# Reordering the opening of the last stage of a four-layer graph kernel, with both product banks in turn from its first pair

## What was changed

Sweep 5's last row: `comb` on PE, and the three first masks (`look`) and `fin_a` on DVE, are now entered on the last pair of the sweep, behind the sum of the accumulators (before, the masks ran ahead of that sum, and `comb` three pairs later). The rest of the chain moves up by one to four pairs, except `s_hi` and `s_lo`. Second-chunk products take the two banks in turn from the first pair; the transposition `tp` and the product `l3w` of that row take turns of the same rotation. The root and scaling of output rows 0 to 5 move one row earlier, and row 6 has a root of its own. On PE, `weigh` is split by chunk, and the first chunk of pair u-1 is weighed ahead of the rank products of pair u.

```diff
         else:
             due("PE", c - 2, "tpx", k, r)
             due("ACT", c, "tx", k, r)
             due("DVE", c, "sum", k, r)
-            due("PE", c + 3, "comb", k, r)
-            due("DVE", c + 5, "fin_a", k, r)
-            due("ACT", c + 5, "relu", k, r)
-            due("DVE", c + 6, "length", k, r)
-            due("ACT", c + 6, "root", k, r)
-            due("DVE", c + 7, "fin_b1", k, r)
-            due("DVE", c + 8, "fin_b2", k, r)
-            due("ACT", c + 8, "square", k, r)
-            due("DVE", c + 9, "fin_b3", k, r)
-            due("ACT", c + 9, "root", k, r)
-            due("DVE", c + 10, "fin_c", k, r)
-            due("PE", c + 11, "tp", k, r)
-            due("ACT", c + 11, "keep_x", k, r)
-            due("ACT", c + 12, "tt", k, r)
-            due("PE", c + 13, "l3w", k, r)
+            due("DVE", c, "look", 6, 0)
+            due("DVE", c, "look", 6, 1)
+            due("DVE", c, "fin_a", k, r)
+            due("DVE", c, "look", 6, 2)
+            due("PE", c, "comb", k, r)
+            due("ACT", c + 1, "relu", k, r)
+            due("DVE", c + 2, "length", k, r)
+            due("ACT", c + 3, "root", k, r)
+            due("DVE", c + 4, "fin_b1", k, r)
+            due("DVE", c + 5, "fin_b2", k, r)
+            due("ACT", c + 6, "square", k, r)
+            due("DVE", c + 7, "fin_b3", k, r)
+            due("ACT", c + 8, "root", k, r)
+            due("DVE", c + 9, "fin_c", k, r)
+            due("PE", c + 10, "tp", k, r)
+            due("ACT", c + 10, "keep_x", k, r)
+            due("ACT", c + 11, "tt", k, r)
+            due("PE", c + 12, "l3w", k, r)
             due("ACT", c + 13, "s_hi", k, r)
             due("DVE", c + 14, "s_lo", k, r)
...
     c = n_pairs + (NB - 1) * NPR - 1
-    due("DVE", c + 11, "out_var", 6, NB - 1)
-    due("ACT", c + 9, "out_root", 6, NB - 1)
-    for I in range(NB - 1):
-        due("DVE", c + 14 + 2 * I, "out_scale", 6, I)
+    due("DVE", c + 10, "out_var", 6, NB - 2)
+    due("ACT", c + 12, "out_root", 6, NB - 2)
+    due("DVE", c + 14, "out_scale", 6, NB - 2)
+    due("DVE", c + 10 - NPR, "out_var", 6, NB - 3)
+    due("ACT", c + 12 - NPR, "out_root", 6, NB - 3)
+    for I in range(NB - 2):
+        due("DVE", c + 14 - NPR + 3 * I, "out_scale", 6, I)
     due("DVE", n_all - 3, "out_z", 6, NB - 1)
...
-    psf_from = max(c for c in at_c["DVE"] for step, k, r in at_c["DVE"][c] if step == "s_lo") + 1 - n_pairs
...
-            turn = 0 if u + 1 < psf_from else 1 - turn
...
+    bank_users = [("comb", 0), ("second", 0)]
+    for u in range(NB * NPR):
+        if u + 1 < NB * NPR and chunks_of(u + 1) == 2:
+            bank_users.append(("second", u + 1))
+        bank_users += [(step, r) for step, k, r in at_c["PE"].get(n_pairs + u, ()) if step in ("tp", "l3w", "rows")]
+    bank_users.append(("rows", NB - 1))
+    second_bank = {user: (n + 1) % 2 for n, user in enumerate(bank_users)}
+    bank_before = {user: bank_users[n - 2] if n > 1 else None for n, user in enumerate(bank_users)}
...
             for u in range(NB * NPR):
                 pe.wait_ge(mask_done, u + 1)
+                if u:
+                    weigh(u - 1, 0)
                 if u % NPR:
                     pe.wait_ge(carry_done, seconds_to(u))
                 if chunks_of(u) == 2:
                     second_rest(u)
                 first(u)
-                if u:
-                    weigh(u - 1)
+                if u and chunks_of(u - 1) == 2:
+                    weigh(u - 1, 1)
                 if u + 1 < NB * NPR and chunks_of(u + 1) == 2:
                     second_own(u + 1)
                 for args in steps("PE", n_pairs + u):
                     step(*args)
-            weigh(NB * NPR - 1)
+            weigh(NB * NPR - 1, 0)
             rows_out(NB - 1)
```

More of the change, by code:

```diff
@@ L437, in s_slot, with by_chunks, support_bank, scaled_rows @@
         return S_top[:] if m == 0 else S[:, G - m, :]
-    psf_from = max(c for c in at_c["DVE"] for step, k, r in at_c["DVE"][c] if step == "s_lo") + 1 - n_pairs
[L441 to L446, removed]
-            turn = 0 if u + 1 < psf_from else 1 - turn
-            second_bank[user], bank_before[user] = turn, last_in.get(turn)
-            last_in[turn] = user
-    second_bank["rows", NB - 1], bank_before["rows", NB - 1] = 1 - turn, last_in[1 - turn]
+    bank_users = [("comb", 0), ("second", 0)]
[6 more added lines that the diff above has]
+    bank_before = {user: bank_users[n - 2] if n > 1 else None for n, user in enumerate(bank_users)}
+    def by_chunks(bank):
+        return bank.rearrange("p (q n) -> p q n", q=Q)
+    def support_bank(r):
+        return by_chunks(second_banks[second_bank["l3w", r]]) if r == NB - 1 else PSF
+    def scaled_rows(r):
+        return slice(0, (NB - 2) * Q) if r == NB - 3 else gs(r)
     with nc.Block() as block:
@@ L602, in step @@
                     act.wait_ge(tp_done, tps["tp", k, r])
-                    src = PSF_flat if (k, r) == (5, NB - 1) else PST
+                    src = second_banks[second_bank["tp", r]] if (k, r) == (5, NB - 1) else PST
                     if k == 1:
@@ L618, in step @@
                     act.wait_ge(w_done, NB + r + 1)
-                    top = G - Q * r
+                    top, SU = G - Q * r, support_bank(r)
                     if r == 0:
-                        nc.scalar.activation(S_top[:, 0:D], PSF[:, Q - 1, 0:D], ACT.Copy, scale=SCALE).then_inc(shi_done, 1)
+                        nc.scalar.activation(S_top[:, 0:D], SU[:, Q - 1, 0:D], ACT.Copy, scale=SCALE).then_inc(shi_done, 1)
                     if r == NB - 1:
-                        nc.scalar.activation(S[:, 0, 0:D], PSF[:, 0, D:2 * D], ACT.Copy, scale=SCALE).then_inc(shi_done, 1)
+                        nc.scalar.activation(S[:, 0, 0:D], SU[:, 0, D:2 * D], ACT.Copy, scale=SCALE).then_inc(shi_done, 1)
                     n = Q - 1 if r == 0 else Q
-                    nc.scalar.activation(S[:, top - Q + 1:top - Q + 1 + n, 0:D], PSF[:, 0:n, 0:D], ACT.Copy,
+                    nc.scalar.activation(S[:, top - Q + 1:top - Q + 1 + n, 0:D], SU[:, 0:n, 0:D], ACT.Copy,
                                          scale=SCALE).then_inc(shi_done, 1)
@@ L643, in step @@
                 elif what == "out_root":
-                    out_root(slice(0, r * Q))
+                    out_root(scaled_rows(r))
             high_part(0)
@@ L809, in step @@
                 g = gs(I)
-                if what == "consts":
+                if what == "look":
+                    mask(r)
+                elif what == "consts":
                     consts()
@@ L904, in step @@
                 elif what == "s_lo":
-                    top, n = G - Q * r, Q - 1 if r == 0 else Q
+                    top, n, SU = G - Q * r, Q - 1 if r == 0 else Q, support_bank(r)
                     dve.wait_ge(shi_done, r + 2 + (r == NB - 1))
                     if r == 0:
-                        link(stt(S_top[:, D:2 * D], PSF[:, Q - 1, 0:D], SCALE, S_top[:, 0:D].bitcast(f32), ALU.mult,
+                        link(stt(S_top[:, D:2 * D], SU[:, Q - 1, 0:D], SCALE, S_top[:, 0:D].bitcast(f32), ALU.mult,
                                  ALU.subtract))
                     if r == NB - 1:
-                        link(stt(S[:, 0, D:2 * D], PSF[:, 0, D:2 * D], SCALE, S[:, 0, 0:D].bitcast(f32), ALU.mult,
+                        link(stt(S[:, 0, D:2 * D], SU[:, 0, D:2 * D], SCALE, S[:, 0, 0:D].bitcast(f32), ALU.mult,
                                  ALU.subtract))
                     part = slice(top - Q + 1, top - Q + 1 + n)
-                    stt(S[:, part, D:2 * D], PSF[:, 0:n, 0:D], SCALE, S[:, part, 0:D].bitcast(f32), ALU.mult,
+                    stt(S[:, part, D:2 * D], SU[:, 0:n, 0:D], SCALE, S[:, part, 0:D].bitcast(f32), ALU.mult,
                         ALU.subtract).then_inc(s_done, 1)
@@ L925, in step @@
                 elif what == "out_var":
-                    out_var(slice(0, r * Q))
+                    out_var(scaled_rows(r))
                 elif what == "out_scale":
-                    if r == 0:
-                        done = slice(0, (NB - 1) * Q)
+                    if r in (0, NB - 2):
+                        done = scaled_rows(r or NB - 3)
                         rooted()
@@ L963, in _ @@
                         split_lo(c)
-                    if c == n_pairs - 1:
-                        for u in range(LOOK):
-                            mask(u)
                 else:
@@ L1139, in step @@
                     if (k, r) == (5, NB - 1):
-                        pe.wait_ge(psf_free, psf_put["comb", k, r])
-                        transpose(PSF_flat, xr).then_inc(tp_done, 1)
+                        bank_free(("tp", r))
+                        transpose(second_banks[second_bank["tp", r]], xr).then_inc(tp_done, 1)
                     else:
@@ L1152, in step @@
                     else:
+                        SU = support_bank(r)
+                        if r == NB - 1:
```

(28 more changed lines are left out.)

## The program it belongs to

```python
# x: 8192 x 64, adj: 8192 x 8192 float32, about 0.2% nonzero plus the diagonal
x = layernorm(x + L0(x, adj))     # a tanh net, and adj @ (x B^T) - rowsum(adj) * (x B^T)
x = layernorm(x + L1(x, adj))     # three products with adj (Chebyshev)
x = layernorm(x + L2(x, adj))     # adj @ x, two weights, relu, rows divided by their length
def L3(input, adj, weight, bias):
    support = input @ weight
    mask = (adj != 0).astype(support.dtype)
    rank = cumsum(mask, axis=1)
    deg = rank[:, -1:]
    k = minimum(deg, 100.0)
    pos = rank - (deg - k)
    w = mask * where(pos > 0, 0.5 ** (k - pos), 0.0)
    return w @ support + bias
x = layernorm(x + L3(x, adj))
```

## Baseline

| | before |
|---|---|
| median of 3 | 2907.8 us (2906.5 to 2908.22) |
| profiled execution | 2913.75 us, span 2910.8 us |
| PE matmul busy | 2767.7 us (95%) |
| DVE busy | 1974.7 us (68%) |
| ACT busy | 1655.1 us (57%) |
| HBM traffic over the span | 395 GB/s |
| mask, L737, 264 times | 313.2 us, 1188 ns each |
| carry from ACC and from PSF, L742 | 135 and 121 times, 1207 and 1206 ns each |
| exponential from ACC and from PSF, L534 | 399 and 121 times, 1115 and 1113 ns each |

### Profiler output for the unedited kernel

One profiled execution on the slowest core, in us unless ns is written; L12 is line 12 of the kernel. 1 busy time (PEld: TensorE's weight loads), 2 busy tenths in 40 slices (PEclk: granted clock), 3 DMA queues, 4 the chain that ended last, 5 costly groups with the idle time before them and its releaser, 6 DMA issues.

```text
span 2910.8 us, 33477 instructions
## 1 busy us (share of the span) xinstructions
PE 2767.7 (95%) x12834; PEld 1739.6 (60%) x12834; DVE 1974.7 (68%) x1982; ACT 1655.1 (57%) x1676; POOL 15.6 (1%) x31
## 2 busy tenths in 40 slices
PE   8999999999999999999999999999886999999997
PEld 3446566775678875788847888543333455455544
DVE  2125366875788876889848899532114799999997
ACT  1125355663567754677725777311004788888887
POOL 0000000000000000000000000000000000000000
PEclk9999999999999999999999999999998999999999
DMA  9999999999999999999999999999998899999996
GB/s 358 415 421 396 398 405 421 404 411 393 421 408 368 376 384 422 419 381 376 377 409 404 384 376 376 398 421 421 421 421 341 325 411 420 421 420 421 420 421 249
DMA packets 160077, 1152.25 MB, mean 396 GB/s; under 512 B 18144, under 2 KB 18384, under 8 KB 20656
## 3 DMA queue, kind: packets, MB, share of 16 engines
q1 hardware_dynamic: 158464, 1147.21, 97.4%
q0 software_dynamic: 1088, 2.48, 0.2%
q10 hardware_dynamic: 368, 0.43, 0.0%
HBM read 1147.95 MB, written 2.10 MB: 395 GB/s over the span
## 4 chain that ended last, share of the span: by engine, by line
PE 76%; DMA 15%; DVE 3%; ACT 3%; issue 2%; SPq 0%; DVEq 0%; ACTq 0%
PE ACC L1041 27%; DMA raw<-in_at 15%; PE ACC L1048 13%; PE ACC L1029 13%; PE ACC L1183 7%; PE PST L1216 7%; PE PSF L1183 3%; ACT Wf L534 2%; DVE M L742 1%; DVE lo L729 1%; PE PSF L1128 1%; DVE M L737 1%; PE PSF L1132 1%; DMA raw<-in_at_tail 1%; PE PSF L1151 1%
## 5 line engine op out<-in xcount | busy, mean ns | idle before, releaser
L729 DVE TENSOR_TENSOR lo<-raw,hi 128x1024 fp32r<-128x1024 f32 x896 | 1048.0, 1220 | 293.3 <-ACT hi L521 288.8
L521 ACT CAST hi<-raw 128x1024 fp32r<-128x1024 f32 x896 | 896.9, 1049 | 496.7 <-issue 253.4
L1041 PE MATMUL ACC<-hi,T 128*128 128x512 f32 x3584 | 892.2, 391 | 12.7 <-ACT hi L521 8.6
L1041 PEld LDWEIGHTS ACC<-hi,T 128*128 128x128 f32 x3584 | 669.4, 188 | 172.9 <-issue 32.9
L1029 PE MATMUL ACC<-raw,XF 128*64 128x512 f32 x2816 | 646.9, 600 | 44.0 <-DMA raw<-in_at 41.6
L534 ACT ACTIVATE Wf<-ACC,w_bias 128x1024 fp32r<-128x1024 f32 x399 | 436.8, 1115 | 105.4 <-PE ACC L1183 84.1
L1048 PE MATMUL ACC<-lo,T 128*128 128x512 f32 x1792 | 483.7, 391 | 2.0 <-DVE lo L729 1.4
L1029 PEld LDWEIGHTS ACC<-raw,XF 128*64 128x64 f32 x2816 | 187.7, 137 | 440.1 <-issue 334.4
L1048 PEld LDWEIGHTS ACC<-lo,T 128*128 128x128 f32 x1792 | 335.2, 188 | 77.7 <-DVE lo L729 9.0
L1216 PE MATMUL PST<-Wf,S 128*128 128x512 f32 x1024 | 336.8, 449 | 0.6 <-ACT Wf L534 0.3
L737 DVE TENSOR_SCALAR M<-raw 128x2048 bf16<-128x2048 f32 (+1 forms) x264 | 313.2, 1188 | 25.1 <-DMA raw<-in_at_tail 25.1
(11 more groups left out here) (177 smaller groups left out, 1085.6 us busy)
## 6 DMA issues: line engine op xcount, KB each, us to landing
raw<-in_at SPq DMA_DIRECT2D x832, 1024.0 KB, 8.9
raw<-in_at_tail SPq DMA_DIRECT2D x256, 1024.0 KB, 10.6
raw<-in_at_tail SPq DMA_DIRECT2D x8, 512.0 KB, 10.0
SV<-in_x_cols SPq DMA_DIRECT2D x8, 256.0 KB, 18.9
out<-O POOLq DMA_DIRECT2D x7, 256.0 KB, 6.5
out<-O ACTq DMA_DIRECT2D x1, 256.0 KB, 2.0
w_sb<-in_w POOLq DMA_DIRECT2D x3, 64.0 KB, 8.4
bias<-in_bias_rows ACTq DMA_DIRECT2D x1, 128.0 KB, 9.3
```

Source lines behind the costliest of these rows:

```text
L521: nc.scalar.copy(hi[:, n % NH, s], raw[:, c % NR, s]).then_inc(hi_done, 1)
L729: tt(lo[:, c % NR, s], raw[:, c % NR, s], hi[:, n % NH, s].bitcast(f32), ALU.subtract).then_inc(lo_done, 1)
L1041: ins = mm(acc[:, part], w, hi[:, n % NH, s, part], start=p.opens and s == 0 and i == 0, stop=False)
```

## On the chip

The kernel now needs 5.0% more time.

The changed kernel took 3051.07 us (median of 4, 3049.69 to 3051.93) against 2907.15 us for the kernel before, measured beside it. The ratio is 1.0495, with a 95% interval of 1.0477 to 1.0513: 144 us slower, where 21 us faster had been forecast. The profiled execution took 3051.93 us, its span is 3050.0 us, and its mean granted clock is 0.991, as in the profile of the kernel before, so the clock is not where the time went. That profile, at 2913.75 us, lies 6 us above the median of its kernel, so differences of profiled spans and of medians differ by some microseconds.

A forecast was written before the change was run, and what follows sets the result against it. It took full DMA reads (421 GB/s, floor 648 us) as the limit, PE and DVE nearly equal, and idle reads as the main gain. Opening 18 plus scalings 3 made 21 us saved: 2887 us, range 2873 to 2901.

The forecast's parts named there:

- something that fills a wait of PE: Last stage, PE: the first chunk of the previous pair, weighed ahead of the rank products, fills a wait; given nothing.
- The opening: Start of the last stage, 2220 to 2300 us: earlier accumulator sum and chain, alternating banks win back 18 of 23 us idle DMA.
- TensorE's clock recovering earlier: Start of the last stage: PE's granted clock, 0.66 to 0.87 there, should recover earlier; no separate time given.
- Six scalings moved out of the last row: End of the last stage: the last row loses six output scalings to the row before, worth 3 us.
- Two limits nearly equal in the middle of the stage: From 2600 to 2800 us: DMA full at 421 GB/s, PE busy 190.94 and DVE 189.26 of 200 us.
- The rival for slower: Last stage: weighing ahead of the carried product delays 256 loops by 0.22 us, 56 us in all, 2943 us; slower: chance 0.08.

## Review

### Why the prediction was wrong

The main cause is one wait. The first chunk of pair u-1 was to be weighed ahead of the rank products of pair u, and the prediction gave that nothing, as something that fills a wait of PE. That is the step that failed. There was hardly a wait to fill, as PE was busy 190.94 of 200 us in the middle of the stage, and the move made a new one. The weighing needs the exponential of the chunk whose ranks PE's product `first` had only just written. Standing ahead of the next pair's two products on PE, `second_rest` and `first`, it holds both back until that exponential is done, and the exponential after it needs the second of them. So the stage turns in a loop of weighing 0.70, two products of 0.45, exponential 1.12 and 0.16 us of hand-over: 2.88 us a pair, where PE before ran 2.27 us a pair without a gap. `first` had waited for that exponential before too, as it writes the one bank that the exponential reads. But then only `first` and the exponential stood in the loop, 0.45 + 1.12 us and a hand-over, by estimate 1.7 us, and the other matmuls of a pair filled the exponential's time.

Rows grew from 80.8 to 101.4 us and more. From the end of the first row to the end of the last, the stage took 719.2 us for 575.9, 143 us longer. The first row had ended 4.1 us sooner, so the two profiled spans lie 139 us apart; the medians lie 144 apart. Moving the weighing alone in the kernel before gave 3066.32 us against 2908.67, a loss of 158; putting it back alone in the changed kernel gave 2891.8 us, 159 less.

The other steps of the prediction:

- **The opening, taken to win 18 us: the size was right within what was measured, its parts were not separated.** With the weighing put back, the first row ended 18.2 us sooner than in the kernel before, and reads stood still for 5.6 us for 23, so 17 were won back. In that run the second tile of the stage was masked on landing at 2205.61 us, in the kernel before at 2202.61, so the five sweeps ahead had ended 3.0 us later, and the opening itself may be nearer 21. These are figures of one profile each. By medians the whole gain of that run is 16.9 us (12.5 to 26.8), for 21 forecast. The sum of the accumulators started 6.46 us sooner in the changed kernel, for 6.5 forecast, and the reads stayed full until 2240 us. What the early chain and what the second bank won alone was not tried.
- **TensorE's clock recovering earlier: right.** Before, PE waited 8.4 us for the sum, and the granted clock from 2200 to 2220 us averaged 0.66, between its levels of 1.2 and 2.4 GHz. In the changed kernel the small product `comb` runs there and it is 1.00. That kernel has its dip later: 0.66 from 2250 to 2260 us, behind a stretch of 10 us in which PE was busy 6.35.
- **Six scalings moved out of the last row, taken to win 3 us: the net was right, at 3.6, for no reason that was given.** With the weighing put back, the last row lost 10.6 us, but the row that received the scalings, and a root with them, grew by 7.0. The prediction had no term for that growth, so the agreement is in part luck.
- **Two limits nearly equal in the middle of the stage: right, but nothing was drawn from it for the weighing.** Reads were full at 421 GB/s, PE was busy 190.94 of 200 us, and DVE's two steps of a pair also followed each other without idle time, 2.27 us a pair. At 34.08 MB a row the reads need 80.9 us, and the rows took 80.8. With PE that full, a loop longer than 2.27 us a pair goes into the time: at 2.41 us a pair, with the weighing put between the two products, the kernel took 2935.86 us, 44 more than with it behind both. Which of the limits bound the kernel before, the trace can't say.
- **The rival for slower: the right place, the wrong mechanism and price.** It said that matmul time ahead of the carried product lengthens the loop of carry and product, at one matmul of 0.22 us a pair, 56 us in all. A weighing of one chunk is two matmuls, 0.46 us in a running stream. With pair u-2 weighed in place of u-1, the same matmuls stand ahead, their exponential is old, and the kernel takes 2908.17 us: at most 16 us over the 2891.8 with the weighing put back, and 143 under the changed kernel. Matmul time ahead of the product is not the main cost; the wait on a fresh exponential is, at 0.61 us a pair.

The Trainium skill's page "PSUM — Partial Sum Buffer", under "Engine vs sequencer instructions", says that matmuls start and complete in program order. By that rule a product behind a waiting matmul can't slip past it, and the trace agrees: in the changed kernel's chain `second_rest` follows on the weighing's 0.70 us each time, and the weighing starts 0.14 us behind the exponential's end.

What stays open is the remainder of 16 us of the run that weighed pair u-2 over the one with the weighing put back. Its last three rows are longer, ACT waits longer for PE at a row's end, and its granted clock is lower (0.985 to 0.992 for 0.994 to 0.996); which of these is cause and which effect no run shows.

### What to carry to other kernels

Before an instruction is moved forward on an in-order engine, write down the loop that it closes: what it waits for, what that waits for, and which of these now stands behind the moved instruction; add the durations of one turn and compare the sum with the present period. A consumer moved ahead costs little only if its operand is old: of the kernels here, the one that weighed a pair further back took 2908.17 us, the one that kept the next pair's producers ahead of the weighing 2891.8, and the changed kernel 3051.07. And a sum that comes out close to the present period is not the same as equal to it: 0.14 us a pair was 36 us in all.

### What the runs showed of the hardware that was not expected

Two matmuls of the weighing count 0.46 to 0.47 us on the chain in a running stream, but 0.70 us when PE had stood waiting for the exponential, and 0.14 us more pass from ACT's end to their start. So the wait cost some 0.38 us beside the 0.26 us for which the exponential was still running (PE's idle time is 0.40 us in all, hand-over included); of the 0.61 us a pair that were lost, this is more than half. The ends of matmuls in a profile are modelled, so the split is approximate; the period of 2.88 us is not. TensorE's granted clock hardly fell for these gaps: it was 0.98 from 2600 to 2800 us, with PE busy 164.00 of 200 us.
